# Last two units' maxima added by selecting matmuls, and first- and second-layer expert weights in another order

## What was changed

For the units at positions 14 and 15 the maxima no longer go by DMA into the stack. maxT has 128 partitions, zero beyond its 24 rows of data, and a second matmul into the same bank adds the three rows of a head: its stationary operand is a column of ones at that head's three rows, broadcast over 128 columns. w2 is loaded with eight consecutive rows of the hidden dimension per partition, 8 KB in one piece, in place of eight pieces of 1 KB. Hidden unit p * 8 + c then stands at chunk c, partition p, so the copies to w1t read in steps of 8, and b1 is loaded in that layout at once, in pieces of 32 bytes, without a turn on TensorE.

```diff
+SELECTED = 14
@@ schedule
-    slots[12 * H + 12].pieces.append(("b1", SELF, 0))
@@ Memory
-        self.maxT = [sba(f"maxT{i}", [PARTS * HALF, T, P], BF16) for i in range(2)]
+        self.maxT = [sba(f"maxT{i}", [P, T, P], BF16) for i in range(2)]
+        self.select = sba("select", [P, HALF], BF16)
@@ SyncE
-                sp.dma_start(m.b1_in[:, :], b1.rearrange("e (c p) -> (e c) p", p=P)).then_inc(m.s_b, 16)
+                sp.dma_start(m.b1_sb[:, :, :], b1.rearrange("e (p c) -> p e c", c=FC)).then_inc(m.s_b, 16)
...
-            elif name == "max_rows" and i < OWN_ROWS:
+            elif name == "max_rows" and i < SELECTED:
...
-                sp.dma_start(m.w2_sb[:, n, :, :], w2[n].rearrange("(c p) d -> p c d", p=P)).then_inc(m.s_w2, 16)
+                sp.dma_start(m.w2_sb[:, n, :, :], w2[n].rearrange("(p c) d -> p c d", c=FC)).then_inc(m.s_w2, 16)
@@ TensorE, scores_for_exp
-            pe.wait_ge(m.s_max_rows[h // HALF], 16 * PARTS * (i + 1))
+            if i < SELECTED:
+                pe.wait_ge(m.s_max_rows[h // HALF], 16 * PARTS * (i + 1))
+            else:
+                pe.wait_ge(*m.emptied(("max", *ORDER[i], h // HALF)))
         q, k = m.stack[i % STACKS][h // HALF]
+        rows = ROWS if i < SELECTED else MAX0
         for t in range(T):
-            last = pe.matmul(bank[:, t * S:(t + 1) * S], k[0:ROWS, h % HALF, t * P:(t + 1) * P],
-                             q[0:ROWS, h % HALF, :],
-                             start=True, stop=True)
+            last = pe.matmul(bank[:, t * S:(t + 1) * S], k[0:rows, h % HALF, t * P:(t + 1) * P], q[0:rows, h % HALF, :],
+                             start=True, stop=(i < SELECTED))
+            if i >= SELECTED:
+                last = pe.matmul(bank[:, t * S:(t + 1) * S],
+                                 m.select[:, h % HALF:h % HALF + 1].broadcast_to([P, P]),
+                                 m.maxT[h // HALF][:, :, :].rearrange("r t p -> r (t p)"), start=False, stop=True)
@@ ScalarE, w1t (VectorE's copy of the other half is changed alike)
-                act.copy(m.w1t[n % 2][:, 0, :], m.w1_sb[0][:, bass.ds(e, 1), :].rearrange("p a n -> p (a n)")
+                act.copy(m.w1t[n % 2][:, 0, :].rearrange("p (c q) -> p c q", c=FC),
+                         m.w1_sb[0][:, bass.ds(e, 1), :].rearrange("p a (q c) -> p (a c) q", c=FC)
@@ ScalarE, max
-                if i > 0:
+                if i > SELECTED:
+                    u = (i - 1) * H + (half + 1) * HALF - 1
+                    act.wait_ge(m.b_full[u % B_RING], u // B_RING + 1)
+                elif i > 0:
                     act.wait_ge(m.s_max_rows[half], 16 * PARTS * i)
-                act.copy(m.maxT[half][:, :, :].rearrange("r t p -> r (t p)"),
+                act.copy(m.maxT[half][0:PARTS * HALF].rearrange("r t p -> r (t p)"),
@@ GpSimd, consts
+        for x in m.maxT:
+            start.done(pool.memset(x[:, :, :], 0.0))
+        start.done(pool.tensor_tensor(m.select[:, :], m.identb[:, 0:HALF], m.identb[:, HALF:2 * HALF], ALU.add))
+        pool.wait_ge(start.sem, start.n)
+        start.done(pool.tensor_tensor(m.select[:, :], m.select[:, :], m.identb[:, 2 * HALF:3 * HALF], ALU.add))
```

More of the change, by code:

```diff
@@ L64 @@
 STACKS, HIDDEN = 3, 3
-OWN_ROWS = 16
+SELECTED = 14
 RING_BANKS, A_RING, B_RING = 3, 2, 2
@@ L273, in schedule @@
     return [slots[at] for at in range(first, last)]
-RING = ("turn", "qk", "v", "stack", "max", "ot", "cturn", "proj", "rturn", "logits", "b1", "count", "counted",
+RING = ("turn", "qk", "v", "stack", "max", "ot", "cturn", "proj", "rturn", "logits", "count", "counted",
         "xturn", "down_a")
@@ L340, in shared @@
         self.entry = sb("entry", [P, TOPK, NT, 2])
-        self.b1_in, self.b1_sb, self.b2_sb = sb("b1_in", [E * FC, P]), sb("b1_sb", [P, E, FC]), sb("b2_sb", [P, E, D])
+        self.b1_sb, self.b2_sb = sb("b1_sb", [P, E, FC]), sb("b2_sb", [P, E, D])
     def for_attention(self):
@@ L836, in tensor_attention @@
                 turn_rows(piece, bank, m.rows_sb)
[L837 to L840, removed]
             elif name == "count":
@@ L995, in scalar_attention @@
                     if n == 0:
-                        act.wait_ge(*m.emptied(("b1", SELF, 0)))
+                        act.wait_ge(m.s_b, 16)
                         act.wait_ge(m.s_values, len(ORDER) * H)
@@ L1026, in scalar_attention @@
                 act.wait_ge(*m.filled(piece))
-                if i > 0:
+                if (i, half) == (0, 0):
+                    act.wait_ge(m.s_const, 2)
+                if i > SELECTED:
+                    u = (i - 1) * H + (half + 1) * HALF - 1
+                    act.wait_ge(m.b_full[u % B_RING], u // B_RING + 1)
+                elif i > 0:
                     act.wait_ge(m.s_max_rows[half], 16 * PARTS * i)
-                act.copy(m.maxT[half][:, :, :].rearrange("r t p -> r (t p)"),
+                act.copy(m.maxT[half][0:PARTS * HALF].rearrange("r t p -> r (t p)"),
                          m.bank_of(piece).bitcast(BF16)[0:PARTS * HALF, 0:S]).then_inc(m.frees(piece), 1)
[L1031 to L1035, removed]
             elif name == "stack":
@@ L1263, in vector_attention @@
                     v.wait_ge(m.s_up, 2 * (n - 1))
-                v.tensor_copy(m.w1t[n % 2][:, 1, :], m.w1_sb[1][:, bass.ds(e, 1), :].rearrange("p a n -> p (a n)")
+                v.tensor_copy(m.w1t[n % 2][:, 1, :].rearrange("p (c q) -> p c q", c=FC),
+                              m.w1_sb[1][:, bass.ds(e, 1), :].rearrange("p a (q c) -> p (a c) q", c=FC)
                               ).then_inc(m.s_w1_v, 1)
@@ L1281, in vector_attention @@
                                 ALU.mult).then_inc(m.s_gated, 1)
[L1282 to L1285, removed]
             elif name == "rope":
```

## What the kernel has to compute

```python
x = x + self_attention(layernorm(x))             # 16 heads of 16
x = x + cross_attention(ctx, ctx, layernorm(x), mask)
# mixture of experts, D = 256, hidden 1024
h = gelu(einsum('bsd,edh->bseh', x, w1) + b1)
expert_out = einsum('bseh,ehd->bsed', h, w2) + b2
x = x + (top_p[..., None] * take(expert_out, top_i)).sum(axis=2)
```

## The kernel as it stood

| | |
|---|---|
| median of 3 runs | 729.85 us (726.82 to 731.17) |
| the profiled execution, its own time | 732.77 us |
| its span | 730.8 us |
| TensorE matmul busy | 664.7 us (91%) |
| ScalarE busy | 405.5 us (55%) |
| VectorE busy | 351.2 us (48%) |
| granted TensorE clock, mean | 0.973 |
| DMA | 62240 packets, 78.29 MB, mean 107 GB/s |

### Its profile

One profiled execution on the slowest core, in us unless ns is written; L12 is line 12 of the kernel. 1 busy time (PEld: TensorE's weight loads), 2 busy tenths in 40 slices (PEclk: granted clock), 3 DMA queues, 4 the chain that ended last, 5 costly groups with the idle time before them and its releaser, 6 DMA issues.

```text
span 730.8 us, 15649 instructions
## 1 busy us (share of the span) xinstructions
PE 664.7 (91%) x5027; PEld 519.3 (71%) x5027; DVE 351.2 (48%) x812; ACT 405.5 (55%) x880; POOL 287.8 (39%) x543
## 2 busy tenths in 40 slices
PE   7679999999999999899864999899999999999996
PEld 4445666766667666566542488788999999999995
DVE  2397787776868777768832434411212222121211
ACT  4444657575776777667433665553454544545451
POOL 3233345153442454643272263633424242434322
PEclk9899999999999999989977999999999999999999
DMA  5545445456445555754799552142222222212121
GB/s 132 144 126 159 132 114 173 138 157 173 138 137 155 166 142 148 241 166 131 204 149 174 160 152 52 23 38 39 33 42 36 38 37 37 39 35 44 31 30 22
DMA packets 62240, 78.29 MB, mean 107 GB/s; under 512 B 14446, under 2 KB 52721, under 8 KB 62161
## 3 DMA queue, kind: packets, MB, share of 16 engines
q1 hardware_dynamic: 48841, 62.42, 32.5%
q0 software_dynamic: 8512, 10.26, 9.4%
q10 hardware_dynamic: 4808, 4.61, 2.0%
HBM read 54.52 MB, written 22.35 MB: 105 GB/s over the span
## 4 chain that ended last, share of the span: by engine, by line
PE 66%; SPq 8%; issue 6%; DVE 6%; POOL 5%; ACT 4%; DMA 4%; another core or an unknown queue 0%; ACTq 0%; DVEq 0%; POOLq 0%
PE attention_psum L740 18%; PE attention_psum L747 17%; PE attention_psum L732 6%; PE attention_psum L689 5%; PE attention_psum L704 4%; PE attention_psum L780 4%; PE attention_psum L638 3%; PE attention_psum L644 3%; SPq L586 2%; SPq L571 2%; DMA weights<-maxT 2%; PE attention_psum L633 2%; SPq L564 2%; DVE neg_max L1222 1%; PE attention_psum L818 1%
## 5 line engine op out<-in xcount | busy, mean ns | idle before, releaser
L912 ACT ACTIVATE weights<-attention_psum 128x512 f32<-128x512 f32 x256 | 147.4, 596 | 93.4 <-PE attention_psum L704 81.8
L1222 DVE TENSOR_REDUCE neg_max<-attention_psum 128x2 f32<-128x512 f32 x256 | 168.4, 684 | 51.4 <-PE attention_psum L689 42.0
L740 PE MATMUL attention_psum<-over,v 128*128 128x128 f32 x1248 | 146.4, 275 | 0.0
L747 PE MATMUL attention_psum<-weights 128*128 x624 | 142.8, 380 | 1.9 <-issue 1.8
L740 PEld LDWEIGHTS attention_psum<-over,v 128*128 128x128 f32 x1248 | 143.1, 192 | 0.2
L1006 ACT ACTIVATE weights<-attention_psum,b_sb 128x128 f32<-128x128 f32 x312 | 89.5, 370 | 85.4 <-PE attention_psum L740 71.9
L1486 POOL DMA_INDIRECT out<-over x39 | 63.0, 1616 | 168.8 <-DVE over L1280 160.0
L747 PEld LDWEIGHTS attention_psum<-weights 128*128 128x128 f32 x624 | 115.5, 190 | 17.7 <-issue 3.7
L689 PE MATMUL attention_psum<-weights 99*128 99x256 bf16 x512 | 100.0, 277 | 12.8 <-DVE neg_max L1222 11.9
L1274 DVE TENSOR_TENSOR over<-attention_psum,b_sb 128x256 f32<-128x256 f32 x39 | 16.6, 425 | 197.5 <-PE attention_psum L747 196.2
L704 PE MATMUL attention_psum<-weights 102*128 102x256 bf16 x512 | 99.2, 277 | 13.2 <-DMA weights<-maxT 12.1
(11 more groups left out here) (166 smaller groups left out, 743.9 us busy)
## 6 DMA issues: line engine op xcount, KB each, us to landing
parts<-weights SPq DMA_DIRECT2D x96, 128.0 KB
weights<-parts SPq DMA_DIRECT2D x64, 192.0 KB
weights<-parts SPq DMA_DIRECT2D x64, 128.0 KB
weights<-in_L_ffn_w SPq DMA_DIRECT2D x8, 1024.0 KB
weights<-parts SPq DMA_DIRECT2D x64, 64.0 KB
w_sb<-in_L_ffn_w SPq DMA_DIRECT2D x8, 512.0 KB
weights<-in_L_ffn_w SPq DMA_DIRECT2D x8, 512.0 KB
weights<-in_x SPq DMA_DIRECT2D x8, 256.0 KB, 3.3
```

Of the source, the lines that this page charges most:

```text
L740: last = pe.matmul(m.hT_bank[j % 2][:, c * P:(c + 1) * P], m.w1t[j % 2][:, k, c * P:(c + 1) * P], m.xT[j % 2][:, k, :], start=(k == 0), st ...
L747: last = pe.matmul(m.bank_of(("down_a", TILE, j))[:, 0:D], m.hidT[j % HIDDEN][:, c, :], m.w2_sb[:, bass.ds(expert, 1), c, :].rearrange("p ...
L912: act.activation(m.p[:, u % P_RING, :], m.b_bank[u % B_RING], ACT.Exp, scale=SCALE[ORDER[u // H][0]]).then_inc(m.b_free[u % B_RING], 1)
L1222: v.tensor_reduce(m.neg_max[:, :, h:h + 1], m.a_bank[u % A_RING].rearrange("p (t k) -> p t k", t=T), AXX, ALU.max, negate=True).then_inc(m ...
```

## Forecast, written ahead of the run

TensorE was taken to bound the steady expert tiles, so the gain had to come from the end of attention: minus 9.2 plus 4.5, minus a little for load and clock, about minus 6 us, giving 724 us, range 717 to 730.

## On the chip

New time over old: 0.9966, so close to no change.

| | before | after |
|---|---|---|
| median, 20 runs each | 729.79 us | 727.53 us (724.9 to 731.86) |
| the profiled execution, its own time | 732.77 us | 728.32 us |
| its span | 730.8 us | 726.4 us |
| ScalarE busy | 405.5 us | 443.6 us |
| VectorE busy | 351.2 us | 367.1 us |

The ratio of after to before is 0.9966, 95% interval 0.9949 to 0.9982: 2.5 us faster. The forecast was 6 us.

What follows compares the result with a forecast made beforehand.

Steps and rivals of the forecast that it cites:

- The wait for the last unit's maxima goes, minus 9.2 us, and 64 matmuls come, plus 4.5 us: End of attention: removing the DMA transfer saves 9.2 us; added matmuls cost 3.5 us for the last unit, 1 us for the other.
- No other producer stands close behind that wait: End of attention: the last unit's first scores are through by then, so no other producer would hold TensorE; no size given.
- One more microsecond of ScalarE per tile fits beside 7.25 us of TensorE: Expert tiles: the reordering copies read in steps; even 1 us more of ScalarE per tile was claimed to fit.
- Rows of 8 KB shorten the loads of w2 and bring a little: Loads of w2, queued ahead of the maxima rows: longer rows should shorten them and bring something less than 1 us.
- The higher clock brings a little: End of attention, where the granted clock fell to 0.50 after the wait: a higher clock would bring a little, no separate size.

## Afterwards

### Why the prediction missed

The kernel became 2.5 us faster (ratio 0.9966, 0.9949 to 0.9982), where 6 us were forecast. The main cause: the copies of first-layer weights in steps of 8, which the forecast put at nothing, cost about 4 us, at the start of the expert tiles. With both copies read in order (which leaves out the reordering that the new w2 and b1 need, and is as much work) the changed kernel took 723.05 us (0.9909 of before, 0.9878 to 0.9941): 4.2 us less than with the copies in steps. With plain copies for the first four tiles alone it took 723.44 us (0.9914, 0.9888 to 0.9941), 3.8 us less.

- *The wait for the last unit's maxima goes, minus 9.2 us, and 64 matmuls come, plus 4.5 us.* Right in kind, and 2.3 us too small a gain: with this part alone the kernel took 721.68 us, 7.0 us less than before (0.9904, 0.9875 to 0.9933). One wait was counted, and others went with it: all of TensorE's waits in 340 to 450 us sum to 24.4 us in the trace of before and to 12.2 in that of the maxima alone. The matmuls were not priced by themselves. That the total came within 3.5 us of the forecast is partly luck: this shortfall hid more than half of what the copies cost.
- *No other producer stands close behind that wait.* This missed, without consequence that could be measured. TensorE came to the turn of the first tile's rows earlier and waited 4.0 us there for their gather. With TensorE's turns of these rows put five slots later in its order the wait was gone, and the kernel took 726.13 us, 0.9968 of before, as against 0.9966.
- *One more microsecond of ScalarE per tile fits beside 7.25 us of TensorE.* This is the step that failed. The size was foreseen well enough: ScalarE's copy went from 1057 to 2061 ns, VectorE's from 694 to 1100. And it does fit in steady tiles, where TensorE was full in 600 to 700 us with ScalarE busy 63 us of 100. But the step was judged by the steady stage, and the first tiles overlap the end of attention. There ScalarE's sequence has the copy ahead of work that TensorE waits for. Its lines show it, first with the change, then with plain copies for the first four tiles (start, us, engine, line; L990 and L991 the copy, L1012 and L1016 gelu, L933 the layer norm):

```profile
422.48 2.07 ACT L990 COPY v<-w_sb 128x1024 f32 x1
424.46 1.12 ACT L1012 ACTIVATE weights<-attention_psum,b_sb 128x128 f32<-128x128 f32 x4
...
438.08 2.06 ACT L990 COPY v<-w_sb 128x1024 f32 x1 [0.26 <-issue]
440.05 1.09 ACT L933 ACTIVATE rows_sb<-weights,tmp,rstd 128x256 f32<-128x256 f32 x2
```

```profile
420.65 1.03 ACT L991 COPY v<-w_sb 128x1024 f32 x1
421.94 1.14 ACT L1016 ACTIVATE weights<-attention_psum,b_sb 128x128 f32<-128x128 f32 x4 [0.25 <-PE attention_psum L748]
...
435.59 1.05 ACT L991 COPY v<-w_sb 128x1024 f32 x1 [0.27 <-issue]
436.54 1.09 ACT L933 ACTIVATE rows_sb<-weights,tmp,rstd 128x256 f32<-128x256 f32 x2
```

  Plain, the first of these copies ends before the first layer's matmuls do, and ScalarE even waits 0.25 us for them; in steps, the gelus wait for the copy. From the first first-layer group to the first second-layer group the changed kernel takes 12.55 us (421.83 to 434.38), the one with plain first copies 11.87 (420.01 to 431.88): 0.7 us. The layer norm of the last batch is held back in the same way: from there to the next second-layer group 11.78 us against 10.74, 1.0 us. Then that group of 16 matmuls takes 5.24 us against 3.55, 1.7 us, at a granted clock of 0.68 against 1.00 in 445 to 450 us. In sum 3.4 us of the 4.2, from one trace each. Other traces bear it out: from the first first-layer group to the first full tile it is 35.3 to 35.6 us in the five whose first copies are plain on ScalarE, and 38.8 and 38.9 us in the two with copies in steps and the first turns unmoved. The third term is less certain than the first two: the trace with the weights' order alone has it too (5.31 us), the trace with the turns put later does not (3.55 us), though its copies are in steps as well. Its clock stayed at 1.00 in 440 to 450 us; it was at 0.87 and 0.79 in 420 to 430. None of those five traces has the low stretch in 445 to 450.
- *Rows of 8 KB shorten the loads of w2 and bring a little.* No gain shown: the change with plain copies, 0.9909, is no better than the maxima alone, 0.9904. With the new order of w2, b1 and the copies alone, and the maxima still by DMA, the kernel was 5.1 us slower (1.0070, 1.0039 to 1.0101). In its trace the rows of the maxima, which go by the same queue, let TensorE go on 2.0 us later than before, and the copies cost 3.4 us more by the first full tile. A small loss from the new order shows in another place: TensorE's longest wait for an earlier unit's maxima, in 290 to 340 us, took 3.5 to 6.4 us in the six traces with b1 in pieces of 32 bytes, and 3.0 and 2.6 us in the two without. No w2 load has been issued by then (the first goes at 358.44 us after the change); b1's has, 8 us ahead of these rows in the queue (297.46 and 305.47 us). No run changed b1 alone, and the times do not resolve it.
- *The higher clock brings a little.* It did not come: the low stretch moved, from 0.50 in 400 to 405 us before to 0.59 in 405 to 410 after, with another at 0.68 in 445 to 450.

What stays open: how the 4.2 us divide between ScalarE's and VectorE's copies (with only ScalarE's copy plain the kernel took 724.93 us, 0.9926, 0.9896 to 0.9955, and the stretch at the start of the tiles 35.6 us in its trace), and whether the clock's low stretch follows from the later layer norm.

On the copies: the Trainium skill, "SBUF — State Buffer", section "Door 1: The DMA port swizzle", states that consecutive accesses within one 16-byte line run at full bandwidth and that each access which crosses to a new line pays, so that the free stride for fp32 is 4 elements. The copies here read fp32 in steps of 8, 32 bytes. By that rule each element pays, and the trace agrees: 1057 to 2061 ns on ScalarE.

### What to carry to other kernels

Room on an engine is read stage by stage: a copy that is free beside steady tiles can sit on the path where one stage runs into the next, as here, where it stands in its engine's sequence ahead of work that another engine waits for. Before making an engine's instruction longer, look in the chain of waits for the places where that engine's next instruction is what another engine waits for, and count the longer instruction once for each. When a change has two parts, time each by itself: here one was worth 7.0 us, and the other took 4 to 5 of them back.

### What the runs showed of the hardware

- The same fp32 copy of 128 x 1024 elements took 1057 ns on ScalarE and 694 ns on VectorE when read in order, 2061 and 1100 ns when read in steps of 8 elements and written in order.
- Loads of w2 in pieces of 8 KB in place of 1 KB did not bring a small transfer behind them through sooner: with the new order alone the last unit's maxima, rows of 4 KB each, landed 22.0 us after the first of them was issued (381.36 to 403.31 us), in place of 16.2 (385.18 to 401.34 us; one trace each, with b1 and the copies changed as well).
- Early in attention, in a part that neither part of the change speeds up, TensorE's low clock moved. Two kernels without selecting matmuls (before, and the order alone) had it in 55 to 60 us, at 0.68 and 0.71; the six with them had 1.00 there and the low stretch in 60 to 70 us. Before and after:

```profile
55.00:60.00 5.00, 4.43 (x18) 1.92 (x17) 4.35 (x10) 1.72 (x3) 3.27 (x9) 0.68 0.67 162
60.00:65.00 5.00, 4.55 (x31) 3.46 (x30) 2.91 (x5) 3.03 (x6) 1.94 (x5) 0.98 0.51 159
65.00:70.00 5.00, 5.00 (x41) 3.54 (x40) 3.65 (x8) 1.79 (x4) 1.01 (x4) 1.00 0.49 145
```

```profile
55.00:60.00 5.00, 4.07 (x24) 2.52 (x25) 4.84 (x11) 2.08 (x4) 2.90 (x8) 1.00 0.61 151
60.00:65.00 5.00, 2.89 (x21) 2.15 (x20) 2.88 (x5) 2.52 (x5) 2.28 (x7) 0.95 0.54 165
65.00:70.00 5.00, 5.00 (x34) 3.49 (x33) 2.29 (x6) 1.83 (x4) 0.14 (x1) 0.70 0.39 123
```

  The same 16 matmuls of the value sums start at 67.06 us in the chain of before and at 69.20 us after, having been 0.5 us apart at 42 us: 1.6 us that the part with the maxima appears to pay back. No run took this by itself, and why the stretch moves is open.
